# Fused cross-attention and mixture-of-experts layers: projections and values in the banks of the shifted scores, three score pairs at the head of a turn

## What was changed

- The input transposes, the two projections and the values write banks of PTT; PS holds scores and, at the end of a turn, the transposed maxima.
- TensorE's turn begins with the maxima scores of head pair 0, the values of batch t+1 and the output projection, then pair 1, the transposes, projection 0, pair 2 and projection 1. The other five pairs stand in the loop, in its first five passes (`LEAD = 3`). The maxima are transposed in pass 6 of the same turn.
- The first two sets of shifted scores wait until ScalarE has read projections 0 and 1.
- ScalarE rounds the high parts ahead of the first exponential, and the middle parts after it. GpSimd does its first subtraction, then the router's power, the output bias and (layer 0) a mask conversion, then the second subtraction; before, the router's power and the bias stood ahead of both.
- VectorE's order follows; XNT has two buffers.

```diff
--- before.py
+++ after.py
+LEAD = 3
...
-        XNT = carve(WREG, 5120, CT, T)
+        XNT = [carve(WREG, at, CT, T) for at in (5120, 7168)]
...
+        PROJ = [PTT[0][:, 1, :], PTT[1][:, 0, :]]
+        nm_bf = PS[0][:, :].bitcast(BF16)[0:NPART * NH, 0:T]
...
-                if lc is not None:
-                    held(v_nmt, t.n + 1)
-                    sp.dma_start(QS[t.par][KSTK:KSTK + NPART, :, :], NMT[:, :]).then_inc(s_nml[t.par], 16)
...
+                if ls is not None:
+                    u = t.next()
+                    held(v_nmt, u.n + 1)
+                    sp.dma_start(QS[u.par][KSTK:KSTK + NPART, :, :], NMT[:, :]).then_inc(s_nml[u.par], 16)
...
-                    wait(pool, v_bank, t.done(2) + 16 * t.done(1))
+                    wait(pool, v_bank, 16 * (q.n - 1))
...
                 if lp in (0, 2):
                     rstd(0, v_lnp, nln(lp, z.n) + 5)
+                if la is not None:
+                    pool.wait_ge(a_split, 2 * q.n + 1)
+                    nc.gpsimd.tensor_tensor(QKFLAT, QKFLAT, QKP[0], ALU.subtract).then_inc(g_split, 1)
                 if lr is not None:
-                    k = routed(lr, y.n)
-                    rstd(1, v_lnr, 5 * k + 5)
+                    rstd(1, v_lnr, 5 * routed(lr, y.n) + 5)
                 if lp == 0:
                     add_output_bias(z, lp)
+                if la == 0 and not (isinstance(t.n, int) and t.n < 0):
+                    maxima_mask()
+                if la is not None:
+                    pool.wait_ge(a_split, 2 * q.n + 2)
+                    nc.gpsimd.tensor_tensor(QKP[2], QKFLAT, QKP[1], ALU.subtract).then_inc(g_split, 1)
                 if la in (1, 2):
                     add_output_bias(q, la)
                 if lo == 2:
                     pool.wait_ge(v_res, t.n)
                     xv = Xall[:, bass.ts(y.batch(2), TT), :]
                     nc.gpsimd.tensor_tensor(xv, xv, UALL[:, bass.ts(y.batch(2), TT), :], ALU.add).then_inc(g_base, 1)
...
-                    act.wait_ge(p_a, 4 * q.n + 1)
+                    act.wait_ge(p_a, 3 * q.n + 1)
+                    rows = PTT[0][:, 0, :]
                     if la == 2:
                         for c in range(CT):
-                            ins = nc.scalar.activation(XNT[:, c, :], PS[0][:, c * T:(c + 1) * T], ACT.Identity,
+                            ins = nc.scalar.activation(XNT[q.par][:, c, :], rows[:, c * T:(c + 1) * T], ACT.Identity,
                                                        bias=LNP[:, 1, c:c + 1], scale=LNP[:, 0, c:c + 1])
                     else:
-                        ins = nc.scalar.copy(XNT.rearrange("p a t -> p (a t)"), PS[0][:, :])
+                        ins = nc.scalar.copy(XNT[q.par].rearrange("p a t -> p (a t)"), rows)
                     ins.then_inc(a_bank, 1)
-                    act.wait_ge(p_a, 4 * q.n + 2)
                     wait(act, g_split, 2 * q.n)
                     for i, w in enumerate(projections(la)):
-                        if i == 1:
-                            act.wait_ge(p_a, 4 * q.n + 3)
+                        act.wait_ge(p_a, 3 * q.n + 2 + i)
                         bias = BQ4[r] if w == 0 else BQK[r][:, 1]
                         for c in range(CT):
-                            ins = nc.scalar.activation(QK32[:, w, c, :], PS[1 - i][:, c * T:(c + 1) * T], ACT.Identity,
+                            ins = nc.scalar.activation(QK32[:, w, c, :], PROJ[i][:, c * T:(c + 1) * T], ACT.Identity,
                                                        bias=bias[:, c:c + 1], scale=0.25 if w == 0 else 1.0)
                         ins.then_inc(a_bank, 1)
+                    high_parts()
                     if lc is None:
-                        high_parts()
                         middle_parts()
                 if lc is not None:
                     for pr in range(NH // 2):
...
                         nc.scalar.activation(PT[lc][pr % 4].rearrange("p h a t -> p (h a t)"),
                                              PTT[pr % 2][:, :, :].rearrange("p h k -> p (h k)"), ACT.Exp).then_inc(a_exp, 1)
                         if pr == 0 and la is not None:
-                            high_parts()
-                        if pr == 2 and la is not None:
                             middle_parts()
-                        if lr is not None and pr == (3 if lr == 0 else 7):
+                        if lr is not None and pr == 5:
                             router_input(routed(lr, t.n - 1), lr)
...
+                pair_scores(0)
+                if ls is not None:
+                    u = t.next()
+                    dve.wait_ge(p_v, u.n + 1)
+                    wait(dve, p_pv, QUADS * (u.n - 1))
+                    nc.vector.tensor_tensor(
+                        VA[u.par][:, :, :, 1:1 + HD], PTT[1][:, 1, :].rearrange("p (a h d) -> p a h d", a=TT, h=NH),
+                        BV[ls % 2][:, :].rearrange("p (h d) -> p h d", h=NH).unsqueeze(1).to_broadcast([P, TT, NH, HD]),
+                        ALU.add).then_inc(v_va, 1)
                 if lo is not None:
                     b = y.batch(lo)
                     dve.wait_ge(p_wo, t.n)
...
                     else:
                         uv = UALL[:, bass.ts(b, TT), :]
                         nc.vector.tensor_tensor(uv, uv, pv, ALU.add).then_inc(v_res, 1)
+                if lp == 0:
+                    wait(dve, p_a, 3 * (z.n - 1) + 1)
+                    for a in range(TT):
+                        norm_apply(st, 0, XNS, prepared_rows, a, powers, v_xn)
+                elif lp == 2:
+                    for a in range(TT):
+                        norm_apply(st, 0, UALL[:, bass.ts(z.batch(lp), TT), :], prepared_rows, a, powers, None)
+                    normed_rows = lambda a: UALL[:, z.batch(lp) * TT + a, :]
+                pair_scores(1)
+                pair_scores(2)
                 if lr is not None:
                     k = routed(lr, y.n)
                     b = y.batch(lr)
...
                         norm_stats(rn, 1, routed_rows, a)
                     norm_spread(rn, 1)
                     powers = powers + 1
...
+                pair_scores(3)
+                score(4, 0)
                 if lr is not None:
                     kept = XNall[:, bass.ts(b, TT), 0:C]
                     norm_apply(rn, 1, kept, routed_rows, 0, powers, v_xr)
-                score(0, 1)
+                score(4, 1)
+                if lc is not None:
+                    turn_group(0)
                 if lr is not None:
                     norm_apply(rn, 1, kept, routed_rows, 1, powers, v_xr)
-                score(1, 0)
-                if lc is not None:
-                    turn_group(0)
-                score(1, 1)
-                score(2, 0)
-                score(2, 1)
-                score(3, 0)
+                score(5, 0)
+                if lp == 2:
+                    rows = normed_rows
+                    st = Steps(dve, v_lnp, nln(lp, z.n) + 6)
+                    st.settle()
+                    norm_stats(st, 0, rows, 0)
+                score(5, 1)
+                if lp == 2:
+                    norm_stats(st, 0, rows, 1)
+                    norm_spread(st, 0)
+                score(6, 0)
                 if lc is not None:
                     turn_group(1)
-                score(3, 1)
-                if lc is not None:
                     h = Steps(dve, v_ot, HEAD_STEPS * t.n + 2)
                     invert(h)
+                score(6, 1)
+                if lc is not None:
+                    scale(h)
+                score(7, 0)
+                if lc is not None:
+                    turn_back(h, t, 0)
                 if lp == 1:
                     dve.wait_ge(p_comb, z.n - NB + 1)
                     xv = Xall[:, bass.ts(z.batch(1), TT), :]
                     nc.vector.tensor_tensor(xv, xv, PM[:, :].rearrange("p (a c) -> p a c", a=TT), ALU.add).then_inc(v_comb, 1)
-                score(4, 0)
-                if lc is not None:
-                    scale(h)
+                score(7, 1)
                 if lp == 1:
                     dve.wait_ge(v_comb, z.n - NB + 1)
                     rows = prepared_rows
                     st = Steps(dve, v_lnp, nln(lp, z.n))
                     norm_stats(st, 0, rows, 0)
...
                     norm_stats(st, 0, rows, 1)
-                score(5, 0)
+                    norm_spread(st, 0)
+                if ls is not None:
+                    negated_maxima()
                 if lc is not None:
                     turn_group(2)
                 if lp in (1, 2):
-                    norm_spread(st, 0)
-                score(5, 1)
-                score(6, 0)
-                if lp in (1, 2):
-                    dve.wait_ge(p_a, 4 * (z.n - 1) + 1)
+                    dve.wait_ge(p_a, 3 * (z.n - 1) + 1)
                     norm_apply(st, 0, XNS, rows, 0, powers + 1, v_xn)
-                score(6, 1)
+                if ls is not None:
```

(205 more changed lines are left out.)

87 lines of the change are left out of this document (9 added, 78 removed).

## What the kernel has to compute

```python
x = x + xattn(norm(x), ctx, ctx, mask)      # layer 0
x = x + expert_choice_ffn(norm(x))          # gate, top-k, gelu
x = x + xattn_decay(norm(x), ctx, ctx)      # layer 1
h = self_attention(norm(x) * g + b)         # layer 2
x = x + h
x = x + top2_ffn(norm(x) * g + b)           # gate, top-2, relu
# each attention:
q, k, v = proj(query), proj(key), proj(value)
scores = q @ k.T * HEAD_DIM ** -0.5 (+ mask or decay)
o = softmax(scores) @ v
return o @ wo + bo
```

## Baseline

| | |
|---|---|
| median of 3 runs | 1380.18 us (1379.15 to 1380.62) |
| the profiled execution | 1382.15 us, its span 1380.0 us |
| busy | PE 1132.5 us (82%), DVE 624.2 (45%), ACT 410.7 (30%), POOL 271.2 (20%) |
| chain that ended last | PE 64%, DVE 16%, issue 8%, DMA 5%, ACT 3%, POOL 3% |
| PE idle before the maxima scores (L1388) | 57.3 us, of which 26.9 released by DVE L1067 |
| PE idle before shifted scores (L1409) | 15.2 us, of which 11.6 released by ACT L760 |
| stacked loads STK<-query_key_parts | 96 of each size, 3.7 to 3.9 us from issue to landing |

### Its profile

The page is one execution under the profiler, slowest core; times in us unless marked ns, Lnnn a source line. Parts: engine busy times, 40 slices in busy tenths (PEclk is TensorE's granted clock), DMA queues, the critical chain, the costliest instruction groups (busy, mean ns, idle before and its releaser), DMA issues.

```text
span 1380.0 us, 18608 instructions
## 1 busy us (share of the span) xinstructions
PE 1132.5 (82%) x6488; PEld 744.8 (54%) x6488; DVE 624.2 (45%) x2243; ACT 410.7 (30%) x557; POOL 271.2 (20%) x215
## 2 busy tenths in 40 slices
PE   3798998669999998689899888888875059999992
PEld 2355655424676667556666665455543026667771
DVE  4578777460111012366666667876785100001014
ACT  2243453213111210234333444444532012221210
POOL 5333341000000000311221222223301621111111
PEclk9799999879999999789999999999996569999996
DMA  6744322190112253645542223432222412323415
GB/s 180 159 114 114 98 70 71 46 241 31 61 61 94 89 170 59 156 118 127 128 118 79 70 70 91 105 84 70 72 70 65 152 48 81 110 96 99 140 45 198
DMA packets 99289, 139.78 MB, mean 101 GB/s; under 512 B 15980, under 2 KB 81526, under 8 KB 99204
## 3 DMA queue, kind: packets, MB, share of 16 engines
q1 hardware_dynamic: 96132, 131.46, 34.5%
q0 software_dynamic: 3072, 7.22, 1.5%
HBM read 101.33 MB, written 37.92 MB: 101 GB/s over the span
## 4 chain that ended last, share of the span: by engine, by line
PE 64%; DVE 16%; issue 8%; DMA 5%; ACT 3%; POOL 3%; SPq 1%; DVEq 0%; POOLq 0%; ACTq 0%
PE PTT L1589 16%; PE PS L1600 8%; PE PS L1365 6%; PE PO L1424 5%; DVE JUNK L1067 4%; PE PM L1600 4%; PE PO L1600 4%; PE PTT L1409 4%; PE PM L1444 3%; PE PS L1388 3%; DVE MX L1062 3%; PE PTT L1559 2%; POOL expert_inputs L696 2%; PE PTT L1407 2%; ACT XINT L760 2%
## 5 line engine op out<-in xcount | busy, mean ns | idle before, releaser
L760 ACT ACTIVATE XINT<-PTT 128x1024 f32<-128x1024 f32 x160 | 160.9, 1024 | 114.1 <-PE PTT L1409 65.4
L1388 PE MATMUL PS<-STK 96*128 96x256 bf16 x768 | 142.8, 286 | 57.3 <-DVE MX L1067 26.9
L624 POOL TENSOR_TENSOR RSTD<-VE,POWH 128x2 f32<-128x2 f32 x48 | 34.3, 715 | 639.5 <-DVE VE L902 639.1
L1409 PE MATMUL PTT<-STK 99*128 99x256 bf16 (+1 forms) x768 | 137.3, 276 | 15.2 <-ACT XINT L760 11.6
L1388 PEld LDWEIGHTS PS<-STK 96*128 96x128 bf16 x768 | 56.8, 99 | 140.7 <-DVE MX L1067 57.1
L1067 DVE CUSTOM_DVE_ANT_0 JUNK<-PS,XINT 128x256 bf16<-128x256 f32 x256 | 95.4, 418 | 55.0 <-PE PS L1388 54.6
L1589 PE MATMUL PTT<-YALL,WREG 128*128 128x512 f32 x256 | 114.3, 603 | 2.4 <-issue 2.2
L1600 PE MATMUL PS<-WREG,STK 128*128 128x256 f32 x512 | 113.1, 379 | 0.0
L1589 PE MATMUL PTT<-XINT,WREG 128*128 128x512 f32 (+1 forms) x256 | 111.1, 592 | 0.8 <-issue 0.8
L1067 DVE CUSTOM_DVE_ANT_0 JUNK<-PS,YALL 128x256 bf16<-128x256 f32 x256 | 94.1, 418 | 31.4 <-issue 23.1
L1600 PEld LDWEIGHTS PS<-WREG,STK 128*128 128x128 f32 x512 | 97.3, 190 | 19.1 <-issue 6.7
(11 more groups left out here) (166 smaller groups left out, 1650.9 us busy)
## 6 DMA issues: line engine op xcount, KB each, us to landing
WREG<-in_w SPq DMA_DIRECT2D x32, 1024.0 KB, 5.9
query_key_parts<-QKP SPq DMA_DIRECT2D x24, 768.0 KB, 3.7
STK<-query_key_parts SPq DMA_DIRECT2D x96, 192.0 KB, 3.8
STK<-query_key_parts SPq DMA_DIRECT2D x96, 128.0 KB, 3.7
STK<-query_key_parts SPq DMA_DIRECT2D x96, 64.0 KB, 3.9
expert_inputs<-ZERO SPq DMA_DIRECT2D x1, 4112.0 KB, 22.3
YALL<-expert_inputs SPq DMA_DIRECT2D x8, 514.0 KB, 3.8
WREG<-in_ctxT SPq DMA_DIRECT2D x16, 256.0 KB, 3.4
```

The costliest lines, as they stand in the source:

```text
L760: nc.scalar.activation(PT[lc][pr % 4].rearrange("p h a t -> p (h a t)"), PTT[pr % 2][:, :, :].rearrange("p h k -> p (h k)"), ACT.Exp).then ...
L1388: ins = mm(bk[:, h * T:(h + 1) * T], QS[q.par][0:KSTK, 2 * hp + h, a * P:(a + 1) * P], KS[q.par][0:KSTK, 2 * hp + h, :], start=True, stop= ...
L1409: ins = mm(bk[:, a, :], KS[t.par][0:rows, 2 * pr + h, a * P:(a + 1) * P], QS[t.par][0:rows, 2 * pr + h, :], start=(lc == 2 or (lc == 1 and ...
```

## Forecast, written ahead of the run

TensorE bounds the attention turns, with the loop through the stacked loads closing; layer 0 +15, layer 1 -16, layer 2 nothing, fills +16 and +7, drains -10 give +12: 1392 us, between 1366 and 1412 (slower 0.69).

## Measured

Slower: a run takes 4.9% more time than it did.

The changed kernel takes 1447.45 us (median of 4, 1446.82 to 1448.26) against 1379.88 us before: a ratio of 1.049, 95% interval 1.0472 to 1.0508, slower by 67.6 us. Its profiled execution took 1446.83 us, with a span of 1444.7 us.

What follows compares the result with a forecast made beforehand.

Steps and rivals of the forecast that it cites:

- a loop that had slack: Projection through store and stacked loads to scores: estimated 30.1 us in layer 0, 27 in layer 1, 28 in layer 2.
- the fills cost 16 and 7 us: Each of the two pipelines fills later, the second batch's projection standing behind scores that wait for the first stack: +16, +7.
- layer 0 loses 15 us: Layer 0's six turns, each at +2.4 us under the estimated loop: +15 us.
- layer 1 wins 16 us: Layer 1's eight turns, each at -2 us: -16 us.
- the drains 10: Turns that only drain save waits: -10 us.
- the waits removed at the turn's end: TensorE no longer stands for VectorE's last maxima: 1.32 or 0.47 us at transposed maxima, some 1.7 at scores.
- 0.9 us won for the loop: Rounding ahead of the exponential takes 0.9 us off the loop.
- layer 2 stays as it was: Layer 2's turns, with the loop estimated at 28 us, about what they took: no change.

## Looking back

### Why it became slower, and where the prediction failed

The measured outcome is +67.6 us (1379.88 to 1447.45). The main cause is that the two projections of a turn stand behind three score pairs, the values and the output projection, while everything that follows from them stayed as long: with both projections put back to the head of every turn, and nothing else altered, the kernel took 1417.3 us, which gives back 30 of the 67.6. That order is no full cure, since the score pairs then stand close together and wait 65.8 us for VectorE's maxima (24.0 with the change). Three things come of the late projections:

1. ScalarE's work on the projections now falls on the exponentials. Reading the last projection, rounding the high parts, and rounding the middle parts, which waits for GpSimd's 2.12 us subtraction, stand ahead of the first two exponentials. TensorE waits 0.73 and 1.79 us for them in a layer 0 turn, and up to 2.2 in layer 2. With the long wait comes a stretch at a granted clock of 0.50, of 6.8 us in one of layer 0's five steady turns, of 3.4 us in the other four, and of 6.8 us in most turns of layer 2. Turns went from 27.7 to 31.4 us in layer 0 and from 27.7 to 30.5 in layer 2. Most of that is not the clock: with only the filling turns reordered, two layer 0 turns with the same wait of 1.79 us stayed at 1.00 and took 30.4 us. So of the 3.7 us that a layer 0 turn lost, 2.7 are there without the clock and about 1 is the clock's. In layer 1 the turns have waits of 0.51 and 1.57 us too and stay at a granted clock of 1.00; they lost 0.6 us each.
2. The loop from the projection through the parts' store to the stacked loads became so long that it stands just behind: in four of layer 0's five steady turns the stack is there only 0.8 to 1.1 us before the scores that need it. With the middle parts rounded later, the longer wait for exponentials went and the kernel still took 1441.4 us, with 17 waits for the stack where the changed kernel had 5. With stacked loads that no longer wait for the batch's own store to land it took 1447.7 us. With both it took 1409.3: 38 us, of which each alone shows 6 (within the spread) and 0.
3. Both pipelines fill later, since the second batch is projected only after scores that wait 16.9 us for the first stack (9.9 before). With the projections ahead in those two turns alone the kernel took 1429.3 us, 18 us less.

With the three remedies together (rounding, loads, filling turns) it took 1398.2 us; the remaining 16 us are not settled. The new banks, VectorE's order and GpSimd's order were not undone by themselves.

The prediction, step by step:

- That the change slows the kernel because the projection comes later and closes a loop that had slack: the direction was right, the mechanism was the second in line. The loop was put at 30.1 us in layer 0; in the trace the head of a turn at 124.58 has its stack some 31 us later (last projection ended after 9.9 us, loads issued from 149.41, half of them within about 2.8 us, landing 3.4 later), and the turns stood at 31.4 for another reason. Making the loads early brought the stack 2.3 us sooner after the store in a layer 0 turn and changed nothing by itself; if the loop had set the turns, they would have become shorter by about that much.
- That the fills cost 16 and 7 us: they cost 11.7 and 8.3, 20 us against 23. This step held.
- That layer 0 loses 15 us: it lost 18.5, a size nearly right by luck, from waits for exponentials and not from the loop that was named.
- That layer 1 wins 16 us and the drains 10 through the waits removed at the turn's end: this is the step that failed most, by 35 us. Layer 1 lost 4.4 us and the drains 4.7. The waits were not removed but traded: for VectorE's maxima they fell, from 40.6 to 24.0 us, but the transposed maxima, now ahead of the turn's end, wait 22.7 us in all (17.2 before), the output projection waits 7.6 us for the last heads, and shifted scores wait 53.7 us for exponentials, 14.1 before. For the drains this is read from the waits; no run tried it. The sum credited VectorE's waits and counted the rounding ahead of the exponentials only as 0.9 us won for the loop, never as time that TensorE waits on ScalarE, though the diff showed the rounding ahead of the exponentials and a wait of the shifted scores on the reading of the projections.
- That layer 2 stays as it was: this failed too. It lost 16.3 us, by the same queue (waits of 1.17 and 2.23 us for exponentials in a turn), and by the clock (0.84 to 0.94 over its turns, 0.94 to 1.00 before); how the two share it no run tells.
- The clock had no term in the sum. In layer 0 it cost 1 to 1.7 us a turn beside the wait of 1.8 us that it came with (turns of 30.4 us with that wait at the full clock, some 31.3 with 3.4 us at 0.50, and 32.1 with 6.8).

The Trainium skill, page "TensorE: Matmul & The Clock Gate", section "HAM oscillation — how this bites in real kernels", describes a kernel in which every tile waits, is throttled again and starts cold, and takes half of the throttled time as the loss. The trace agrees that it recurs, in each of layer 0's five steady turns of the changed kernel, and that work runs at about half speed in it: 1.94 against 1.07 us for the same work. The measured loss is smaller than half: about 1 us for a stretch of 3.4 us and 1.7 us for one of 6.8. What decides whether the clock falls is left open: it stayed at 1.00 behind layer 1's 1.57 us, and behind the same 1.79 us in two layer 0 turns of the kernel with reordered filling turns.

### What to carry to other kernels

When a stage moves later in one engine's stream, price the queue of every engine that serves it: here the work on the projections met the exponentials on ScalarE, and TensorE waited (0.73 and 1.79 us in a layer 0 turn). A change that removes waits from one bound is worth no more than the distance to the next one, so remove suspects in pairs as well as singly (later rounding 6 us, earlier loads 0 us, but 38 together). In a pipeline look at the filling turns on their own: a new order can put the second batch behind a wait that only the first has there (18 us in two turns).

### What the runs showed of the hardware

- The granted clock fell to 0.50 around single waits of 1.5 to 2.7 us in an otherwise busy stream (6.8 us at 0.50 in one layer 0 turn and 3.4 us in four more, all with a wait of 1.79 or 1.80 us; a first pair of scores at 1.04 instead of 0.61 us after 1.90 and 2.72; 1.03 after 1.51). It stayed at 1.00 behind the 1.57 and 1.50 us in layer 1 turns of the changed kernel, and behind 1.79 us in two layer 0 turns of the kernel with reordered filling turns. The length of the wait alone does not tell.
- A slow stretch cost less than half its length: layer 0 turns with the same wait took 30.4, some 31.3 and 32.1 us with 0, 3.4 and 6.8 us at 0.50.
- Because the slow stretch comes with the wait, its cost depends on what stands there: at the head of a turn, behind a wait for the stack, it is the values and part of the output projection (2.92 us for the values after a wait of 1.90, 1.89 at the full clock), behind which the projections for the next stack stand.
